# Weighted expert results scatter-added into the output rows instead of a combining stage, with moves inside attention

## What was changed

- `combine` is gone. The attention stage stores the residual rows in the output's order into `sum_dram` (three transfers an image instead of two), and each scattered row carries the token's row number and the probabilities of its two chosen experts. The copy of the normalized rows for the second choice (`post_second` on ScalarE) and the kept tables of choices are gone.
- In `experts`, VectorE computes each row's weight (`weigh`), ScalarE scales the block's result by it (`scale`), and GpSimd scatters it with addition into `sum_dram`. Within an expert no row of `sum_dram` is hit twice, so scatters run beside each other, but each waits for all before it at every fourth block (`DRAIN`), and at an expert's first block, by a table (`drain_int`) that VectorE computes before the loop. At the end two transfers copy `sum_dram` to the output.
- In `attention`, query couple 5 goes from head slot 9 to 8, value step 1 on VectorE from the beginning of slot 7 to the end of slot 6, `post_moments` from slot 7 to slot 8, and the layernorm of the next image from slots 6, 7, 8 to slots 7, 8, 8.

```diff
-NORM_SLOT = {6: 0, 7: 1, 8: 2}
+NORM_SLOT = {7: (0,), 8: (1, 2)}
-COUPLE_SLOT = {0: 0, 1: 1, 3: 2, 5: 3, 7: 4, 9: 5}
+COUPLE_SLOT = {0: 0, 1: 1, 3: 2, 5: 3, 7: 4, 8: 5}
...
-                sp.dma_start(h2_dram[bass.ds(i, 1), 0:2 * PTILE, :].rearrange("a (t p) d -> p (a t) d", t=2),
-                             h_back[0:PTILE, p, 0:2, :]).then_inc(h2_out[p], 16)
+                patches = sum_dram[bass.ds(i, 1), 0:2 * PTILE, :].rearrange("a (g w) d -> w (a g) d", w=GRID)
+                for t in range(2):
+                    sp.dma_start(patches[t * TILE_COLS:(t + 1) * TILE_COLS, :, :], h_back[0:PTILE, p, t, :]).then_inc(h2_out[p], 16)
...
-            def post_second(i, p):
-                act.activation(routed[:, p, 1, :, 0:DIM], routed[:, p, 0, :, 0:DIM], ACT.Copy).then_inc(x2_copied, 1)
...
-                    if front and h == 7:
-                        value(i + 1, 1 - p, 1)
...
+                    if front and h == 6:
+                        value(i + 1, 1 - p, 1)
...
+        def copy_out(q, c):
+            q.wait_ge(all_stored, 1)
+            part = slice(c * 2 * EXPERTS, (c + 1) * 2 * EXPERTS)
+            q.dma_start(flat_out[part, :], flat_sum[part, :]).then_inc(copied_out, 16)
...
             def store(j, u):
                 pool.wait_ge(goal_ready, j + 1)
-                pool.wait_ge(y_ready, j + 1)
+                pool.wait_ge(result_ready, j + 1)
-                pool.indirect_dma_start(results_dram[:, :], ...
+                if u % DRAIN == 0:
+                    pool.wait_ge(added, 16 * (j + 1))
+                else:
+                    before = pool.value_load(drain_int[0:1, bass.ds(j, 1)], min_val=16, max_val=16 * (BLOCKS + 1))
+                    pool.wait_ge(added, before)
+                pool.indirect_dma_start(sum_dram[:, :], bass.IndirectOffsetOnAxis(goal_int[:, u, :], 0),
+                                        result[:, u, :], None, compute_op=ALU.add).then_inc(added, 16)
...
+            def scale(j, u):                      # ScalarE, last in middle(j + 1)
+                act.wait_ge(y_ready, j + 1)
+                act.wait_ge(weight_ready, j + 1)
+                if not isinstance(j, int) or j >= AHEAD:
+                    act.wait_ge(added, 16 * (j - u % DRAIN - AHEAD + DRAIN + 1))
+                act.activation(result[:, u, :], summed[:, u % 2, :], ACT.Copy, scale=weight[:, u % 2:u % 2 + 1]).then_inc(result_ready, 1)
...
+            def weigh(j, u):                      # VectorE
+                dve.tensor_copy(of_now[:, :], past[:, bass.ds(j, 1), :]...).then_inc(now_ready, 1)
+                dve.wait_ge(rows_in[u], of_slot(j, u, 16) + 16)
+                dve.tensor_tensor_reduce(chance[:, 0, :], rows[:, u, CHANCES:ROW], inverse[:, :], ..., ratio[:, 0:1]).then_inc(ratio_ready, 1)
+                dve.wait_ge(now_ready, j + 1)
+                dve.tensor_tensor_reduce(chance[:, 1, :], rows[:, u, CHANCES:ROW], of_now[:, :], ..., ratio[:, 1:2]).then_inc(ratio_ready, 1)
+                dve.wait_ge(ratio_ready, 2 * (j + 1))
+                dve.reciprocal(ratio[:, 0:1], ratio[:, 0:1]).then_inc(inverted, 1)
+                dve.wait_ge(inverted, j + 1)
+                dve.tensor_tensor(weight[:, u % 2:u % 2 + 1], ratio[:, 1:2], ratio[:, 0:1], ALU.mult).then_inc(weight_ready, 1)
...
             def middle(j, u):                     # VectorE
                 h_half(j - 1, u - 1)
                 goal(j + 1, (u + 1) % AHEAD)
                 x_half(j + 1, u + 1)
+                weigh(j - 1, (u - 1) % AHEAD)
                 finish(j - 1, (u - 1) % AHEAD)
```

More of the change, by code:

```diff
@@ L535 @@
 TOKENS = IMAGES * N
-ROW = DIM + 1
+GOAL = DIM
+CHANCES = DIM + 1
+ROW = CHANCES + EXPERTS
 SPACE = -(-(TOKENS + 127) // 128) * 128
@@ L562, with attention @@
           for a in (0, BANK) for c in range(3) if max(a, c * N) < min(a + BANK, (c + 1) * N)]
-def attention(nc, txt, basis_w, core, head_residual, value_w, value_b, router_w, h_dram, h2_dram, rows_dram, kept,
+def attention(nc, txt, basis_w, core, head_residual, value_w, value_b, router_w, h_dram, sum_dram, rows_dram, kept,
               w1, w1_raw, w1_in):
-    picks, pick_probs, places, importance = kept
+    places, importance = kept
     with ExitStack() as ctx:
@@ L860, in _ @@
             pool.memset(values[:, :, :, :, HEAD_DIM:HEAD_DIM + 1], 1.0).then_inc(consts, 1)
[L863 to L866, removed]
+            pool.iota(order_int[:, EXPERTS:EXPERTS + 1], [[0, 1]], base=0, channel_multiplier=1).then_inc(order_in, 1)
+            pool.iota(order_int[:, EXPERTS + 1:EXPERTS + 2], [[0, 1]], base=0, channel_multiplier=4682).then_inc(order_in, 1)
             pool.iota(order_int[:, 0:EXPERTS], [[-1, EXPERTS]], base=EXPERTS, channel_multiplier=0).then_inc(order_in, 1)
@@ L908, in places_of @@
                 step(pool.tensor_tensor(of_pick[:, :, :, :], pick[:, :, :, :], over_picks(share[:, :, :]), ALU.mult))
[L910 to L913, removed]
+                step(pool.tensor_tensor(routed[:, p, :, CHANCES:ROW], of_pick[:, :, 0, :], of_pick[:, :, 1, :], ALU.add))
                 pool.wait_ge(ranks_ready, i + 1)
@@ L918, in places_of @@
                 pool.nop(nofuse=True)
-                step(pool.tensor_copy(routed[:, p, :, :, DIM:ROW], goal[:, :, :, :]))
+                step(pool.tensor_copy(routed[:, p, :, GOAL:GOAL + 1], goal[:, :, :]))
                 step(pool.tensor_tensor(of_pick[:, :, :, :], pick[:, :, :, :], over_picks(share[:, :, :]), ALU.mult))
@@ L933, in scatter @@
                         pool.indirect_dma_start(rows_dram[:, :], bass.IndirectOffsetOnAxis(place_int[0:rows, p, t, k:k + 1], 0),
-                                                routed[0:rows, p, k, t, :], None).then_inc(scattered[p], 16)
+                                                routed[0:rows, p, t, :], None).then_inc(scattered[p], 16)
             def keep_latents(i, p):
@@ L1099, in body @@
                         post_transposed(i - 2)
-                    if place and h == POST_SECOND:
-                        post_second(i - 2, p)
                     if place and h == POST_EXP:
@@ L1364, in body @@
                         layernorm_stats(i + 2, p, STATS_SLOT[h])
+                    if post and h == 8:
+                        post_moments(i - 1)
                     if h == 8:
@@ L1382, in body @@
                         post_stats(i - 1, 1 - p, POST_STATS_SLOT[h])
-                    if post and h == 7:
-                        post_moments(i - 1)
                     if prep and h in NORM_SLOT:
-                        layernorm(i + 2, p, NORM_SLOT[h])
+                        for t in NORM_SLOT[h]:
+                            layernorm(i + 2, p, t)
                     for n in picking[-1:]:
@@ L1535, in post_turn @@
                     for k in range(2):
-                        mm = pe.transpose(ps_m[0:HALF, k, at:at + rows], routed[0:rows, p, 0, t, k * HALF:(k + 1) * HALF],
+                        mm = pe.transpose(ps_m[0:HALF, k, at:at + rows], routed[0:rows, p, t, k * HALF:(k + 1) * HALF],
                                           ident[0:rows, 0:rows])
@@ L1661, in _, with experts @@
             run(pe, prologue, body, epilogue)
-RESULTS = TOPK * TOKENS
 INNER = HIDDEN // 128
 PAIR = 8
-DEPTH = 4
 AHEAD = 8
+DRAIN = 4
 assert BLOCKS % AHEAD == 0
-def experts(nc, w1, w2, rows_dram, results_dram, places, w1_raw, w1_in):
+def experts(nc, w1, w2, rows_dram, sum_dram, places, importance, w1_raw, w1_in, out):
     with ExitStack() as ctx:
@@ L1716, in experts @@
         hidden = sb("hidden", [128, 2, HIDDEN])
+        last_end = hidden[:, :, :].rearrange("p v n -> p (v n)")[:, 0:BLOCKS * EXPERTS].rearrange("p (j e) -> p j e", e=EXPERTS)
         hT_hi = sb("hT_hi", [128, 2, HIDDEN], F32R)
         hT_lo = sb("hT_lo", [128, 2, HIDDEN], F32R)
+        summed = sb("summedB", [128, 2, DIM])
         result = sb("result", [128, AHEAD, DIM])
+        ones = sb("onesB", [128, 128])
+        expert_int = sb("expert_int", [128, EXPERTS], I32)
+        expert_no = sb("expert_no", [128, EXPERTS])
+        inverse = sb("inverseB", [128, EXPERTS])
+        of_now = sb("of_now", [128, EXPERTS])
+        chance = sb("chance", [128, 2, EXPERTS])
+        ratio = sb("ratio", [128, 2])
+        weight = sb("weightB", [128, 2])
         ps_x = psum("ps_x", [HALF, 2, BANK])
@@ L1747, in experts, with of_slot, used @@
         y_ready = sem("y_ready")
-        stored = [sem(f"stored{i}") for i in range(AHEAD)]
+        ones_ready = sem("ones_ready")
+        imp_mm = sem("imp_mm")
+        balance_step = sem("balance_step")
+        now_ready = sem("now_readyB")
+        ratio_ready = sem("ratio_ready")
+        inverted = sem("inverted")
+        weight_ready = sem("weight_ready")
+        result_ready = sem("result_ready")
+        all_stored = sem("all_stored")
+        copied_out = sem("copied_out")
+        added = sem("addedB")
+        drain_ready = sem("drain_ready")
         block = ctx.enter_context(nc.Block())
```

(88 more changed lines are left out.)

188 lines of the change are left out of this document (40 added, 148 removed).

## What the kernel has to compute

```python
h = h + attention(layernorm(h))            # (16, 324, 192)
flat = layernorm(h).reshape(5184, 192)
probs = softmax(flat @ router_w.T)         # 8 experts
topk_probs, topk_idx = top_k(probs, 2)
importance = probs.sum(axis=0)             # over all tokens
running = 1 + (1 - 0.9) * (importance - 1) + 0.01
balanced = topk_probs / running[topk_idx]
balanced = balanced / balanced.sum(axis=-1, keepdims=True)
outs = silu(flat @ w1[e].T) @ w2[e].T      # for each expert e
h = h + (outs[topk_idx] * balanced).sum(axis=1)
```

## Where the time went without the edit

| what | before |
|---|---|
| median of 3 runs | 1298.1 us |
| the profiled execution's own time | 1298.03 us |
| its span | 1296.3 us |
| TensorE busy | 1009.4 us (78%) |
| VectorE busy | 776.8 us (60%) |
| ScalarE busy | 576.9 us (45%) |
| GpSimd busy | 353.4 us (27%) |
| DMA | 118.26 MB, mean 91 GB/s |
| attention, 375 to 775 us: TensorE busy in each 40 us | 36.0 to 37.6 us |
| expert loop, 935 to 1175 us: TensorE busy in each 40 us | 38.8 to 39.3 us |
| expert loop, VectorE busy in each 40 us | 19.4 to 20.0 us |
| VectorE, chained steps on 128x8 numbers, start to start | 0.20 us |
| VectorE, one step on 128x704 numbers | 0.89 us |

### One profiled run, no edit

One profiled execution on the slowest core, in us unless ns is written; L12 is line 12 of the kernel. 1 busy time (PEld: TensorE's weight loads), 2 busy tenths in 40 slices (PEclk: granted clock), 3 DMA queues, 4 the chain that ended last, 5 costly groups with the idle time before them and its releaser, 6 DMA issues. The chain is left out here.

```text
span 1296.3 us, 26622 instructions
## 1 busy us (share of the span) xinstructions
PE 1009.4 (78%) x7372; PEld 842.5 (65%) x7373; DVE 776.8 (60%) x2088; ACT 576.9 (45%) x1177; POOL 353.4 (27%) x657
## 2 busy tenths in 40 slices
PE   1659884587998999999999999518999999999300
PEld 1659883366777777777777777306888887888200
DVE  3569996454666767677777665326444544445355
ACT  0057871144555556556555655315444444444100
POOL 2112212000033223333333333651222222222322
PEclk9978996588999999999999999757999999999655
DMA  8460002335344334444444432124211111111287
GB/s 190 90 161 19 19 22 61 77 74 163 97 117 105 97 97 107 116 110 108 110 116 106 112 94 74 34 70 130 59 56 56 52 55 57 52 53 40 58 232 206
DMA packets 117863, 118.26 MB, mean 91 GB/s; under 512 B 19263, under 2 KB 108660, under 8 KB 117808
## 3 DMA queue, kind: packets, MB, share of 16 engines
q1 hardware_dynamic: 98956, 90.90, 27.6%
q0 software_dynamic: 11008, 20.76, 5.3%
q10 hardware_dynamic: 7844, 5.92, 1.8%
HBM read 49.53 MB, written 28.51 MB: 60 GB/s over the span
## 5 line engine op out<-in xcount | busy, mean ns | idle before, releaser
L1197 DVE TENSOR_REDUCE row_max<-ps_s 128x2 f32<-128x648 f32 x248 | 201.1, 811 | 132.2 <-PE ps_s L1473 130.4
L1035 ACT ACTIVATE probs<-ps_t 108x512 f32<-108x512 f32 (+1 forms) x384 | 201.0, 574 | 57.1 <-PE ps_t L1499 52.2
L1498 PE MATMUL ps_t<-q_lo,lat_one 128*108 128x324 f32 (+2 forms) x768 | 200.1, 298 | 3.3 <-DMA q_lo<-max_rows 1.9
L1499 PE MATMUL ps_t<-q_hi,lat_t 128*108 128x324 f32 (+2 forms) x768 | 189.2, 288 | 0.0
L1473 PE MATMUL ps_s<-lat_q,q_hi 128*128 128x324 f32 x481 | 132.6, 355 | 38.2 <-DMA q_hi<-q_couple 36.7
L1808 POOL DMA_INDIRECT results<-result,goal_int x88 | 86.5, 983 | 247.6 <-DVE result L1949 220.7
L1498 PEld LDWEIGHTS ps_t<-q_lo,lat_one 128*108 128x108 f32 x768 | 135.6, 177 | 7.8 <-issue 4.1
L1499 PEld LDWEIGHTS ps_t<-q_hi,lat_t 128*108 128x108 f32 x768 | 135.9, 177 | 1.5 <-issue 0.2
L1473 PEld LDWEIGHTS ps_s<-lat_q,q_hi 128*128 128x128 f32 x481 | 80.6, 195 | 78.0 <-DVE row_max L1197 26.3
L952 POOL TENSOR_TENSOR h_back<-h_back,scaled 128x192 f32<-128x192 f32 x48 | 28.7, 598 | 361.5 <-DVE scaled L1214 242.1
L2042 PE MATMUL ps_y<-w_both,hT_hi 128*128 x352 | 114.3, 381 | 5.8 <-issue 3.5
(11 more groups left out here) (267 smaller groups left out, 2246.3 us busy)
## 6 DMA issues: line engine op xcount, KB each, us to landing
q_hi<-q_couple SPq DMA_DIRECT2D x384, 81.0 KB
lines<-in_x SPq DMA_DIRECT2D x8, 1176.0 KB
rows<-rows_by_expert SPq DMA_DIRECT2D x88, 96.5 KB, 1.9
q_lo<-q_lo SPq DMA_DIRECT2D x96, 81.0 KB
part<-results SPq DMA_DIRECT2D x32, 147.0 KB
w_raw<-in_L_ffn_w SPq DMA_DIRECT2D x1, 3072.0 KB, 14.0
w_raw<-in_L_ffn_w SPq DMA_DIRECT2D x2, 1536.0 KB, 13.5
part<-results SPq DMA_DIRECT2D x16, 192.0 KB
```

Of the source, the lines that this page charges most:

```text
L1035: act.activation(probs[:, slot, a:b], ps_t[0:KEYS, a:b], ACT.Exp, scale=SCORE_SCALE).then_inc(probs_ready, 1)
L1197: dve.tensor_reduce(row_max[:, p, 2 * j:2 * j + chunks], src[:, :].rearrange("p (c m) -> p c m", c=2)[:, 0:chunks, 0:N], AX, ALU.max).then ...
L1498: pe.matmul(ps_t[0:KEYS, a:b], lat_one[:, p, keys], q_lo[:, p, queries], start=True, stop=False)
L1499: mm = pe.matmul(ps_t[0:KEYS, a:b], lat_t[:, p, keys], q_hi[:, p, queries], start=False, stop=True)
```

## Expected

The prediction took a closed ScalarE-VectorE chain of 3.9 us a block, above TensorE's 3.45, to bound the expert loop. It summed 1298 - 57 - 18 + 4 + 39 = 1266 us, range 1225 to 1303.

## Timing with the edit

Run time went down by 0.9%.

The changed kernel takes 1284.85 us (median of 5 runs, 1281.33 to 1286.88) against 1294.92 us of the kernel before in the same series: a ratio of 0.991, 95% interval 0.9886 to 0.9934, so 10.1 us faster. The profiled execution took 1285.91 us, its span is 1284.1 us.

A forecast was written before the change was run, and what follows sets the result against it.

The forecast's parts named there:

- the end: After the expert loop: the 84 us combining stage goes, last scale, scatter and copy of some 27 us replace it; gain 57 us.
- attention: Attention stage: of 42 us of TensorE waits for query copies (27.6) and values (14.4), 18 us counted as gained.
- the start of the experts stage: Before the expert loop: seven chained VectorE steps, two of them 0.89 us long, delay the weights; 4 us lost.
- the loop: Expert loop: a block takes 3.9 us instead of TensorE's 3.45; over 88 blocks 39 us are lost.
- the ring: Expert loop: hT_hi, x_hi, x_lo, weighing, result, scale, next hT_hi form a closed chain of 3.9 us a block.
- the 0.98 us: Expert loop: time taken for the chain's step from hT_hi to x_hi, with silu between.
- The waits of the scatters fit in their four blocks: Expert loop: the scatters' waits fit within four blocks; no loss counted for them.
- nobody else waits for it: Expert loop before the change: no other engine waits for VectorE's result step.
- I count 18 of the 42 us as gained: Attention: earlier query couple 5, earlier second value step and a dropped ScalarE copy gain 18 us; an extra store takes some back.
- The copy of 3.98 MB: At the end: copy from DRAM to DRAM, 18 us at the old combining stage's rate.
- The other side: Slower case: weighing 1.7 us, block 4.5 us, attention gains nothing; 92 us lost against 57 gained, 1337 us; chance of slower 0.15.

## Review

### Why the prediction was right in its direction and wrong in its size

The main cause of the measured outcome: dropping the combining stage saved 63 us at the end (87.4 us from the last hT_lo to the end of the span before, 24.3 after), and 53 us of it were lost in the expert loop (308.0 to 361.2 us), because ScalarE now scales a block's result before it may take the next block's hT_hi (hT_hi and hT_lo are the high and low part of the turned hidden rows, the operands of the second layer; x_hi and x_lo those of the first). That the scaling's place is the cause was shown by moving it alone one block later, with everything else left in: the loop took 308.5 us, and the kernel 1235.1 us instead of 1284.9.

- **The direction, right; the size, wrong.** The forecast was 1266 us, 32 below the 1298.1 known then; measured were 1284.85, 10 below the 1294.92 of the same series, inside the stated range of 1225 to 1303 but a third of the forecast gain. The four terms were the end (-57 us), attention (-18), the start of the experts stage (+4) and the loop (+39); by the profiled spans they came out at -63, -7, +5 and +53. All had the right sign. Two steps failed, the price of the loop and the gain in attention, and both in the direction of a smaller gain.
- **The loop: the ring was foreseen, its path and its price were wrong.** The prediction said that weighing on VectorE and scaling on ScalarE close a ring of 3.9 us a block, longer than TensorE's 3.45: hT_hi to x_hi 0.98 with silu between, x_lo, weighing, sum, scaling, next hT_hi, a loss of 39 us; measured were 53.2. That the scaling before the next hT_hi closes a ring was right. The step that failed is the 0.98 us, which lets silu start as soon as hT_hi ends and so leaves TensorE out; in the kernel before, silu is seen waiting 0.79 us for TensorE's first layer, and the sum put that wait at nothing. After the change silu waited for the first layer in 54 of 85 periods (hT_hi to x_hi was then 1.37 us in the median), and in the other 31 the sum waited for the second layer. Without these waits the steps as measured (0.96, 0.40, 0.34, 0.94, 0.59, 0.36) would add up to an estimated 3.59 us; the periods were 3.93 to 4.35 us.
- **The ring that held runs through TensorE:** second layer, sum, scaling, hT_hi, hT_lo, second layer. With the weighing moved behind the sum, out of the other ring, this one still took 3.93 us in the median block and the loop 347.0 us, 39.0 more than before the change. That this equals the 39 us forecast is chance: the forecast added up another path. The remaining 14 us came with the weighing in its place, where it was taken at 1.1 us and took 0.94, or 1.24 in the 39 blocks whose first weighing step was held up beside an adding scatter.
- **The scatters were not free.** "The waits of the scatters fit in their four blocks" held for the waits as far as the trace goes: ScalarE's scaling always waited for the sum, never longest for a scatter. But with plain scatters, without addition and without waits among them (a kernel that leaves out the sum in the output), the loop took 352.8 us, so 8.4 of the 53.2 us go with the adding scatters. They cost this only while the ring is there: with the scaling one block later, and all adding scatters in, the loop took 308.5 us. A smaller slip: of the result before the change the prediction said that nobody else waits for it; GpSimd's scatter did (220.7 us), off the path that set the pace.
- **Attention: the other step that failed.** "I count 18 of the 42 us as gained" summed TensorE's waits for queries (27.6 us) and for values (14.4) as if what stood behind them were free. The experts stage began 7.3 us earlier (859.7 us instead of 867.0), not 18. With the earlier query couple alone in the kernel before, waits for queries fell from 27.6 to 6.2 us and waits for VectorE's maxima rose from none listed to 13.3 us: TensorE reached the scores sooner and found their buffer not yet read by VectorE. The moved value step traded 14.3 us of waits for 7.6 us for normalized rows, which had been moved to later slots in the same edit. All moves inside attention, alone on the kernel before, were worth 9.4 us (1285.9 against 1295.3).
- **The end, right: 57 us forecast, 63 measured.** The copy of 3.98 MB was taken at 18 us from the rate of the old stage (226 GB/s at 0.82 busy) and landed 14.3 us after its issue; the adding scatter took longer than the old one, 1.55 us on GpSimd and 3.5 us to land instead of 0.98 and 2.3.
- **Before the loop, right: 4 us forecast, 5.0 measured.** The forecast counted only the seven extra table steps, and these took 3.1 us (866.63 to 869.77 us in the trace after). Another 1.1 us came from the set-up of the weights, which VectorE does right before the first hT_lo (2.66 us from the start of x_lo to it, 1.53 before) and which the forecast left out.
- **The other side did not come.** It needed 1.7 us of weighing, 4.5 us a block and no gain in attention; the weighing took 0.94 to 1.24 us, a block 4.15, and attention gained 7.3.

### What to carry to other kernels

When a small step is added to a software pipeline of in-order engines, follow the order of each engine once around and look for a closed chain from one block to the next: 0.46 us of scaling on an engine that was under half busy cost 53 us over 88 blocks, and nothing once it stood one block later. When adding up such a chain, take into it what each step is seen waiting for in the trace before, here silu for TensorE. Test a suspected ring by moving a link, not by removing it: the move that helped (scaling a block later) and the move that helped little (weighing behind the sum) run the same instructions. A wait that ends is worth only the distance to the next one: before counting a mended wait as gained, look at which engine the waiting one meets next.

### What the runs showed of the hardware that was not expected

- Scattering with addition costs GpSimd 1.55 us a scatter of 128 rows of 768 bytes, the plain one 0.98 before and about 0.95 in the run with plain scatters; landing took 3.5 us against 2.3.
- A VectorE copy of 128x8 numbers between two tiles in SBUF, 0.16 us as a rule, took 0.30 to 0.52 us in 39 of 88 blocks of the changed kernel: in all those, and only in those, that started 0.51 to 0.73 us after an adding scatter's start on GpSimd. In one block the scatter starts at 941.44 us and the copy ends at 942.47, 1.03 us later; all 39 ended 1.02 to 1.04 us after it. The 42 copies that started 0.15 to 0.50 us after a scatter's start took 0.16 us. With the scaling one block later no copy fell into that stretch, and 85 of 88 took 0.16 us. The Trainium skill, page "SBUF — State Buffer", section "Who interferes with whom", says that copies are among the VectorE operations that can take a port pair shared with GpSimd, and that the second of the two to come is blocked. A delay beside a GpSimd scatter agrees with that, but here only copies that started 0.51 us or more into the scatter were held, and they were let go 0.5 us before its end (1.55 us), so it was no block for the scatter's whole time; that it is this port, and not something else of the scatter, no run here shows. In the kernel with plain scatters nine copies started 0.71 to 0.72 us after a scatter's start: eight took 0.20 to 0.22 us and ended 0.92 to 0.93 us after it, so a plain scatter may do the same with an earlier end; none fell between 0.32 and 0.71 us to settle it.
